# Filler matmuls between the attention steps, a scale that carries gamma, and weight splits in steps on GpSimd

## The edit

`pe_fill` puts matmuls that nobody reads into the bank of the next transposes, once that bank is free: in layer 1 one after the text logits and one after the first image logits of each pair, and four more in the first pair; in layer 2 two at each of these places, four more in the first pair, and two between the second and the third tile's transposes. GpSimd's factor of the deviation is no longer a constant but `dev_scale`, which VectorE makes once from gamma as `(T - 1) ** -0.5 / max(|gamma|, 1e-30)`. The second weights are split in nine steps an expert: expert 0's and two thirds of expert 1's one step after each deviation, the residual's bias in three parts after the last three, then the rest of expert 1 and expert 2; expert 3's wait until the experts' input has been split (`x2T_lo_ready`).

```diff
@@ -58,11 +58,13 @@
 GH = HEADS // GROUPS
 HW = 32
 BIG = -1.0e30
+TINY = 1.0e-30
 EPS = 1e-5
 NCONV = 5
 GELU_TABLES = "gelu_and_others"
 LOG_TABLES = "natural_log_exp_and_others"
 PE_TAPS = 2
+FILL_FRONT, FILL_STEP = 4, ((1, 1, 0), (2, 2, 2))
 FILL_FIRST, FILL_TAPS, FILL_AFTER = 4, 4, 5
 
 
@@ -681,10 +685,10 @@
             else:
                 pe.wait_ge(dve_turned, NL - first + u + 1)
 
-        def pe_turn_probs(pe, s, u):
+        def pe_wait_turn_bank(pe, s, u):
 
             banks = T_BANKS[s]
-            bank, n = banks[u % len(banks)], tile_rows(u)
+            bank = banks[u % len(banks)]
             if u >= len(banks):
                 pe_wait_turned(pe, s, u - len(banks))
             elif bank in Q_BANKS[s]:
@@ -694,6 +698,16 @@
             elif bank == TEXT_V_BANKS[s]:
 
                 pe.wait_ge(v_ready, 1)
+            return bank
+
+        def pe_fill(pe, s, u, n):
+
+            if n and u < NL:
+                pe_keep_clock(pe_wait_turn_bank(pe, s, u), n)
+
+        def pe_turn_probs(pe, s, u):
+
+            bank, n = pe_wait_turn_bank(pe, s, u), tile_rows(u)
             pair, tile = divmod(u, TILES)
             pe.wait_ge(p_ready, NL * s + cell_count(pair, IMAGE_CELL if tile == IMAGES else TEXT_SECOND))
             for c in range(PBLOCKS):
@@ -721,14 +735,18 @@
                 elif s:
                     pe_values_of_texts(1, 0)
                     pe_values_of_texts(1, 1).then_inc(v_psum, 1)
+                pe_fill(pe, s, TILES * pair, FILL_STEP[s][0] + (0 if pair else FILL_FRONT))
                 if after < PAIRS:
                     pe_image_logits(pe, s, after, 0)
+                    pe_fill(pe, s, TILES * pair, FILL_STEP[s][1])
                 if pair in (2, 4):
                     pe_mix(pe, s, pair // 2 - 1, 0)
                 pe_turn_probs(pe, s, TILES * pair)
                 if after < PAIRS:
                     pe_image_logits(pe, s, after, 1)
                 pe_turn_probs(pe, s, TILES * pair + 1)
+                if after < PAIRS:
+                    pe_fill(pe, s, TILES * pair + 2, FILL_STEP[s][2])
                 if s and pair == 1:
 
                     pe.wait_ge(v_ready, 3)
@@ -1226,7 +1244,7 @@
             z = cell_pair(zfactor, pair, cell)
             pool.wait_ge(squares_ready, cell_count(pair, cell))
             ch.link(nc.gpsimd.tensor_tensor(z, z, half_power[:], ALU.pow))
-            nc.gpsimd.tensor_scalar(z, z, (T - 1) ** -0.5, EPS / HD ** -0.5, ALU.mult, ALU.add).then_inc(dev_ready, 1)
+            nc.gpsimd.tensor_scalar(z, z, dev_scale[:], EPS / HD ** -0.5, ALU.mult, ALU.add).then_inc(dev_ready, 1)
 
         def dve_factor(dve, ch, pair, cell):
 
@@ -1235,6 +1253,14 @@
             ch.link(nc.vector.reciprocal(z, z))
             nc.vector.tensor_tensor(cell_pair(zbias, pair, cell), cell_pair(mx, pair, cell), z, ALU.mult).then_inc(zbias_ready, 1)
 
+        def dve_scale_of_deviation(dve, ch):
+
+            dve.wait_ge(ld_late, 16)
+            ch.link(nc.vector.tensor_scalar(dev_scale[:], gamma, -1.0, TINY, ALU.mult, ALU.max))
+            ch.link(nc.vector.tensor_tensor(dev_scale[:], dev_scale[:], gamma, ALU.max))
+            ch.link(nc.vector.reciprocal(dev_scale[:], dev_scale[:]))
+            nc.vector.tensor_scalar(dev_scale[:], dev_scale[:], (T - 1) ** -0.5, None, ALU.mult).then_inc(scale_ready, 1)
+
         def dve_attention(dve, ch, s):
             def values_summed(g):
                 dve.wait_ge(pv_psum, GROUPS * s + g + 1)
@@ -1254,6 +1280,8 @@
 
             for cell in (TEXT_FIRST, TEXT_SECOND, IMAGE_CELL):
                 maxima(0, cell)
+            if s == 0:
+                dve_scale_of_deviation(dve, ch)
             for cell in (TEXT_FIRST, TEXT_SECOND, IMAGE_CELL):
                 factor(0, cell)
             for pair in range(PAIRS):
@@ -1558,25 +1586,42 @@
                             ch.link(ins)
                     ins.then_inc(w_split, 1)
                     pool.wait_ge(w_split, half + 1)
+                def second_step(e, k):
+
+                    at, part_ = divmod(k, 3)
+                    m = slice(FT * e + 2 * at, FT * e + 2 * at + 2)
+                    if part_ == 0:
+                        return nc.gpsimd.tensor_copy(w2_parts[:, m, 0:D], w2[:, m, :])
+                    if part_ == 1:
+                        return nc.gpsimd.tensor_tensor(w2_parts[:, m, D:D + DB], w2[:, m, 128:D], w2_parts[:, m, 128:D], ALU.subtract)
+                    return nc.gpsimd.tensor_tensor(w2_parts[:, m, D + DB:2 * D], w2[:, m, 0:128], w2_parts[:, m, 0:128], ALU.subtract)
+
+                def second_steps(e, first, end):
+
+                    for k in range(first, end):
+                        ins = second_step(e, k)
+                        if k % 3 == 0 or (k == end - 1 and end < STEPS):
+                            ch.link(ins)
+                    if end == STEPS:
+                        ins.then_inc(w2_split, 1)
+
+                pool.wait_ge(ld_w2, 16)
+                pool.wait_ge(scale_ready, 1)
                 for pair in range(PAIRS):
                     for cell in range(CELLS_A_PAIR):
                         pool_deviation(pool, ch, pair, cell)
-                pool.wait_ge(mean_psum, 1)
-                nc.gpsimd.tensor_tensor(xn[:], xn[:], row(R_BO, 3), ALU.add).then_inc(resb_ready, 1)
-                def second_weights(e):
-
-                    for at in range(FT * e, FT * e + FT, 2):
-                        m = slice(at, at + 2)
-                        ch.link(nc.gpsimd.tensor_copy(w2_parts[:, m, 0:D], w2[:, m, :]))
-                        nc.gpsimd.tensor_tensor(w2_parts[:, m, D:D + DB], w2[:, m, 128:D], w2_parts[:, m, 128:D], ALU.subtract)
-                        ins = nc.gpsimd.tensor_tensor(w2_parts[:, m, D + DB:2 * D], w2[:, m, 0:128], w2_parts[:, m, 0:128],
-                                                      ALU.subtract)
-                    ins.then_inc(w2_split, 1)
-
-
-                pool.wait_ge(l_psum, 2 * NL)
-                pool.wait_ge(ld_w2, 16)
-                second_weights(0)
+                        k = CELLS_A_PAIR * pair + cell
+                        if k < STEPS:
+                            second_steps(0, k, k + 1)
+                        elif k < NL - 3:
+                            second_steps(1, k - STEPS, k - STEPS + 1)
+                        else:
+                            i = k - NL + 3
+                            ins = nc.gpsimd.tensor_tensor(xn[:, i, :], xn[:, i, :], rows[:, R_BO, :], ALU.add)
+                            if i == 2:
+                                ins.then_inc(resb_ready, 1)
+                second_steps(1, NL - 3 - STEPS, STEPS)
+                second_steps(2, 0, STEPS)
 
                 pool.wait_ge(res_ready, 2)
                 nc.gpsimd.tensor_copy(pick[:], ident[0:E, 0:E].unsqueeze(2).to_broadcast([E, E, 128]))
@@ -1584,10 +1629,9 @@
                 for t in sumT, oneT:
                     ins = nc.gpsimd.memset(t[:, :, XN:384], 0.0)
                 ins.then_inc(picks_made, 1)
-                second_weights(1)
+                pool.wait_ge(x2T_lo_ready, 2)
+                second_steps(3, 0, STEPS)
                 nc.gpsimd.tensor_tensor(h1[:], h1[:], row(R_L2B, 3), ALU.add).then_inc(resb_ready, 1)
-                for e in range(2, E):
-                    second_weights(e)
 
 
 def _haar():
```

More of the change, by code:

```diff
@@ L85 @@
 LATE = (("spread", 128, (128,)), ("lower", 128, (E * E,)), ("bg", 128, (E,)), ("gate_w", 128, (2, E)),
-        ("b1", 128, (UNITS,)), ("ln1", 128, (2, 2)), ("mean_cols", 128, (3, BC)), ("sum_parts", 2 * E, (E,)), ("b2", 128, (2, E)))
+        ("b1", 128, (UNITS,)), ("ln1", 128, (2, 2)), ("mean_cols", 128, (3, BC)), ("sum_parts", 2 * E, (E,)), ("b2", 128, (2, E)), ("gamma", 128, (1,)))
 TILES, PAIRS = 3, HEADS // 2
@@ L118 @@
 PIECE = 256
+STEPS = 3 * FT // 2
 def _columns(consts):
@@ L166, in build @@
         ident, heads = _parts(early, EARLY)
-        spread, lower, bg, gate_w, b1, ln1, mean_cols, sum_parts, b2 = _parts(late, LATE)
+        spread, lower, bg, gate_w, b1, ln1, mean_cols, sum_parts, b2, gamma = _parts(late, LATE)
+        dev_scale = sb("dev_scale", [128, 1])
         ident_bf = sb("ident_bf", [128, 128], BF16)
@@ L293, in build @@
             sem(n) for n in "pv_psum o_ready den_psum inv_ready on_ready pr_psum res_ready resb_ready".split())
-        mean_psum, image_psum, xc_ready, squares_ready, dev_ready, zbias_ready = (
-            sem(n) for n in "mean_psum image_psum xc_ready squares_ready dev_ready zbias_ready".split())
+        mean_psum, image_psum, scale_ready, xc_ready, squares_ready, dev_ready, zbias_ready = (
+            sem(n) for n in "mean_psum image_psum scale_ready xc_ready squares_ready dev_ready zbias_ready".split())
         x2_ready, x2T_psum, x2T_ready, x2T_hi_ready, x2T_lo_ready = (
@@ L1681, in _layout @@
     o["lower"] = np.broadcast_to(low.reshape(1, -1), (128, E * E))
+    o["gamma"] = np.full((128, 1), f["L0_ffn_gamma"])
```

## The program it belongs to

```
h = tokenizer(x)                      # patches and wavelets, 5 depthwise + pointwise convolutions, layer norm
h = concat([h, txt])                  # 50 image tokens and 128 text tokens a sample, 192 channels
h = h + attn(layernorm(h))            # layer 1: 12 heads of 16, own token masked, softmax
# ffn(layernorm(h)), layer 2 and the experts:
logits = (Q @ K.T) * hd ** -0.5
z = (logits - mean) / (sqrt(sum((logits - mean)**2) / (T - 1)) + 1e-5)
probs = softmax(gamma * z)
x = layernorm(src + probs @ V @ Wo.T + bo)
gate = softmax(x @ Wg.T + bg);  combine = the two largest of 4
y[e] = relu(x @ W1[e] + b1[e]) @ W2[e] + b2[e]       # 4 experts, 192 -> 768 -> 192
out = h + layernorm(x + sum_e combine[e] * y[e])
```

## Baseline

| what | value |
|---|---|
| median of 3 runs | 229.05 us (228.92 to 229.81) |
| profiled execution, time / span of the slowest core | 230.08 us / 228.3 us |
| spans of cores 0 to 7 | 213.4, 228.3, 228.3, 217.2, 222.3, 224.2, 217.2, 227.4 us |
| their mean granted clocks | 0.906, 0.838, 0.838, 0.876, 0.865, 0.861, 0.876, 0.846 |
| busy on core 2: PE, DVE, ACT, POOL | 90%, 49%, 44%, 39% |
| 13 filler matmuls in a row at full clock | 2.91 us |
| core 2: second layer's first logits, start of its last mix | 108.13 us, 152.57 us |
| GpSimd, means: copy, short and long difference of second weights | 0.58, 0.52, 0.86 us |
| GpSimd, residual with bias, all three tiles at once | 1.40 us |

### Profiler output for the unedited kernel

How to read it: one execution, slowest core, us unless ns; L and a number is a source line. 1 busy time by engine, 2 the same in 40 slices (tenths; PEclk the granted TensorE clock), 3 DMA queues, 4 the chain that set the end, 5 groups by cost and what they waited for, 6 DMA issues and landing times.

```text
span 228.3 us, 3753 instructions; the slowest of 8 cores (213.4 to 228.3 us)
## 1 busy us (share of the span) xinstructions
PE 204.6 (90%) x1355; PEld 143.4 (63%) x1355; DVE 112.5 (49%) x284; ACT 100.2 (44%) x293; POOL 88.3 (39%) x170
## 2 busy tenths in 40 slices
PE   0599999999899997999998998988997999999990
PEld 0599989665535535565564555443545988889980
DVE  0239455415632431351355446572379783446745
ACT  2232523455333214323777737553134566656512
POOL 3099500489882800000433323384099960000000
PEclk9999999999955556999975555555899999999998
DMA  5999960000004054000000000000000000000001
GB/s 119 290 224 273 293 254 0 1 4 0 0 3 138 0 210 207 0 3 0 0 0 3 3 0 0 3 0 0 3 0 0 0 0 3 0 1 0 3 1 48
DMA packets 3100, 11.91 MB, mean 52 GB/s; under 512 B 451, under 2 KB 1418, under 8 KB 2826
## 3 DMA queue, kind: packets, MB, share of 16 engines
q1 hardware_dynamic: 2496, 11.33, 16.4%
q10 hardware_dynamic: 586, 0.35, 0.7%
HBM read 11.40 MB, written 0.27 MB: 51 GB/s over the span
## 4 chain that ended last, share of the span: by engine, by line
PE 74%; DVE 11%; ACT 6%; DMA 3%; issue 3%; POOL 2%; SPq 0%; DVEq 0%; ACTq 0%; POOLq 0%
PE PS L700 9%; PE PS L831 8%; PE PS L854 8%; PE PS L755 6%; PE PS L649 5%; PE PS L631 5%; PE PS L401 3%; PE PS L771 3%; DMA haar<-in_haar 3%; PE PS L764 3%; PE PS L371 2%; PE PS L472 2%; ACT probs L1031 2%; PE PS L360 2%; PE PS L532 2%
## 5 line engine op out<-in xcount | busy, mean ns | idle before, releaser
L700 PE MATMUL PS<-early,probs 128*128 128x128 f32 (+1 forms) x108 | 28.3, 397 | 5.5 <-ACT probs L1031 4.6
L1228 POOL TENSOR_TENSOR zfactor<-zfactor,half_power 128x2 f32<-128x2 f32 x18 | 12.4, 691 | 52.8 <-ACT turned L1053 52.7
L700 PEld LDWEIGHTS PS<-early,probs 128*128 128x128 f32 (+1 forms) x108 | 17.4, 200 | 17.4 <-issue 10.2
L1222 DVE TENSOR_REDUCE mx<-PS 128x2 f32<-128x356 f32 x36 | 18.2, 526 | 20.2 <-PE PS L662 11.0
L1041 DVE COPY turned<-PS 128x384 f32<-128x384 f32 (+1 forms) x30 | 16.3, 547 | 18.4 <-PE PS L700 17.7
L1299 DVE TENSOR_TENSOR hid_lo<-hid,hid_hi 128x370 fp32r<-128x370 f32 x24 | 14.8, 625 | 16.6 <-ACT hid L1104 12.9
L1101 ACT ACTIVATE hid_hi<-PS,late 128x370 fp32r<-128x370 f32 x24 | 13.7, 570 | 19.2 <-PE PS L854 19.2
L831 PE MATMUL PS<-hid_hi,w_parts 128*128 128x370 f32 x72 | 20.4, 337 | 0.2 <-DVE hid_lo L1299 0.2
L755 PE MATMUL PS<-turned,va 128*32 128x178 f32 (+1 forms) x192 | 17.5, 472 | 1.2 <-issue 1.2
L649 PE MATMUL PS<-kT,qT 32*64 32x178 f32 x96 | 17.5, 453 | 0.0
L1031 ACT ACTIVATE probs<-PS,zbias,zfactor 128x178 f32<-128x178 f32 x36 | 16.1, 512 | 1.0 <-DVE zbias L1236 1.0
(11 more groups left out here) (226 smaller groups left out, 424.2 us busy)
## 6 DMA issues: line engine op xcount, KB each, us to landing
w<-in_w SPq DMA_DIRECT2D x1, 2304.0 KB, 10.5
w<-in_w SPq DMA_DIRECT2D x1, 1536.0 KB, 23.0
w<-in_w_rest SPq DMA_DIRECT2D x2, 768.0 KB, 14.2
w_qk<-in_w_qk SPq DMA_DIRECT2D x2, 576.0 KB, 16.6
rows<-in_rows SPq DMA_DIRECT2D x1, 768.0 KB, 18.4
w_pw<-in_w_pw SPq DMA_DIRECT2D x1, 720.0 KB, 15.3
pl_cols<-in_pl_cols SPq DMA_DIRECT2D x1, 576.0 KB, 8.7
pg_cols<-in_pg_cols SPq DMA_DIRECT2D x1, 576.0 KB, 10.7
```

Source lines behind the costliest of these rows:

```text
L700: ins = nc.tensor.transpose(PS[:, bank, 128 * c:128 * c + n], probs[0:n, u % PRING].rearrange("p j t -> p (j t)")[:, 128 * c:128 * c + 128 ...
L1222: nc.vector.tensor_reduce(cell_pair(mx, pair, cell), by_two(bank_of(s, pair, cell)), AX.X, ALU.max, negate=True).then_inc(mx_ready, 1)
```

## Forecast, written ahead of the run

TensorE, mostly at its lower clock in both attention layers, was taken to bound the end. Sum: 229.05 - 11.9 (first layer) - 9.5 (second) - 1 (output projection) + 2 (fillers) = 208.6 us; predicted 208 us, between 201 and 219.

## Timing with the edit

Change in run time: -3.5%.

The kernel after takes 221.52 us, median of six runs (220.94 to 223.79); the kernel before took 229.44 us in the same comparison. The ratio is 0.9652, 95% interval 0.9555 to 0.9749: faster by 3.5%, but slower than the range that was forecast (201 to 219 us). The profiled execution took 223.79 us; its slowest core, core 3, has a span of 222.0 us, while the other seven cores end between 211.4 and 216.3 us.

A forecast was written before the change was run, and what follows sets the result against it.

The forecast's parts named there:

- That the faster side would win, and by the clock: Whole kernel: faster by over 0.5%, chance 0.90, within 0.5% 0.03, slower 0.07; fillers hold TensorE's clock; 208 us.
- First layer, forecast at -11.9 us: First attention layer: clock held; last mix of values starts at 76.14 us on core 0, 88.06 on core 2, so -11.9 us.
- I expect them to hold the clock in both layers on the slowest core: Both attention layers: 15 and 36 filler matmuls in TensorE's short pauses keep the slowest core's clock up; -11.9 and -9.5 us.
- The case named as the other side: Clock falls all the same; 51 fillers at 0.45 us in a pauseless TensorE cost 10 to 20 us, about 240 us; slower 0.07.
- a clock that holds in the first layer alone: Case between the two sides: clock held only in the first attention layer, 217 to 222 us; no chance of its own.
- Second layer at full clock, forecast at -9.5 us: Second attention layer, 44.5 us before: ScalarE limits at 5.0 us a pair, 30 for six, some 5 to start and drain.
- Fillers' time that fits in no pause, forecast at +2 us: TensorE in both attention layers: fillers' own time that does not fit in pauses costs about 2 us.
- The output projection, forecast at -1 us: Output projection behind the second layer's attention: gains about 1 us more with the clock held.
- The split in steps, forecast at -0.5 us behind the layer: GpSimd's split moves into its waits; leaving the layer norm's side is worth 0.5 us, eaten by occasional late deviations.

## Review

### Why the prediction was wrong

The main cause of the measured outcome: the change holds TensorE's clock through the first layer on all cores, but not through the second. In the second of the six pairs of the second layer (pair 1) TensorE still waited 0.53 and 1.16 us for exponentials. Behind that the granted clock of the profiled execution fell to 0.50 on every core, and on the slowest core it stayed there for 36 us, in which TensorE was busy all the time and 22 fillers (matmuls whose result nobody reads) took 11.6 us. The slowest core was not always the same one, but in each of the six executions it had the lowest or nearly the lowest mean clock, 0.913 to 0.925. With 7 more fillers put into those two waits and 5 into the next such wait, the kernel took 211.6 us in place of 221.5, with every core of the profiled execution at a mean clock of 0.990 or more; with the same 12 in other pairs the clock fell at the same wait and the kernel took 218.4 us.

- **That the faster side would win, and by the clock: right.** The forecast was 208 us (201 to 219); measured were 221.52 us, ratio 0.9652. The direction stands, the size does not.
- **First layer, forecast at -11.9 us, from one core that kept its clock beside one that lost it: the mechanism right, the size too large by 2.8 us.** The clock is 1.00 on all cores between 54 and 86 us, and the slowest core reaches the end of the layer 9.1 us sooner (98.0 to 88.8). With fillers in this layer alone, and the second weights split in steps, the kernel took 217.4 us; with the steps and without any fillers 226.5 us, again 9.1 us apart. Most of the excess was in the comparison: the two cores of the kernel before were not in step when both still had the full clock. The same transposes, core 0 and then core 2:

```profile
57.63 0.52 PE L700 MATMUL PS<-early,probs 128*128 128x128 f32 x3 [0.79 <-ACT probs L1031]
...
59.82 0.52 PE L700 MATMUL PS<-early,probs 128*128 128x128 f32 x3 [0.79 <-ACT probs L1031]
```

So 2.2 of the 11.9 us were there before the clock fell, and 9.7 us were the clock's.

- **"I expect them to hold the clock in both layers on the slowest core": this is the step that failed.** It had no support in the second layer, since no core had held the clock there before; fillers in fixed places were taken to fill the waits without a look at how long each wait was. Two fillers of 0.22 us stood ahead of a wait of which 1.16 us remained. On the slowest core the part from the fillers behind the first layer to the sums of the second grew from 55.5 to 64.0 us, while the forecast had it 9.5 us shorter.
- **The case named as the other side, fillers in a TensorE that has no pauses at the low level: it came true, in one layer.** It was priced at 240 us because it was thought of as everywhere or nowhere. Between, the forecast saw 217 to 222 us for a clock that holds in the first layer alone, and yet left its upper part out of the range. The time came out there, in part by chance: the clock held in the first layer alone is 217.4 us, measured with fillers there and none in the second layer, and the 36 fillers of the second layer added some 4 us to that, which the forecast had only in the other case.
- **Second layer at full clock, forecast at -9.5 us: mis-sized.** With 12 more fillers in the three long waits, and the clock held, this part took 51.3 us where the kernel before took 55.5: 4.2 us. From the first logits to the sums it was 41.2 us (98.96 to 140.20), not 35. The estimate took ScalarE's 5.0 us a pair as the pace of all pairs. In that trace the text logits of consecutive pairs start at 110.54, 117.71, 124.10 and 129.98 us, 5.9 to 7.2 us apart. ScalarE was busy for 14.60 of these 19.44 us, and TensorE for 18.94, some 6.6 us of it with fillers. So neither engine was full with needed work; the pace came from the waits of one for the other, and the sum had no term for them.
- **Fillers' time that fits in no pause, forecast at +2 us: right in kind only where the clock holds.** At full clock six fillers left out of one pair shortened it by 0.4 us, though they are 1.3 us long. At the low level 22 fillers took 11.6 us, and this part of the kernel was 7.7 us longer than on the slowest core of a kernel without them (64.0 against 56.3 us), where the clock was low for as long.
- **The output projection, forecast at -1 us: too small.** From the sums to the end, with the second weights split where the kernel before did it (the old split), a core took 74.8 us where its clock came back late and 71.9 us where it had held: 2.9 us.
- **The split in steps, forecast at -0.5 us behind the layer, eaten by now and then a late deviation: mis-sized, both ways.** The end of the kernel behind the sums became shorter by 2.8 us at equal clock (71.9 us with the old split, 69.1 with the new, on cores that held it), because VectorE's layer norm and input split no longer run beside GpSimd's. The Trainium skill, page "SBUF — State Buffer", section "SBUF: two separate sides", says that the port pair which VectorE and GpSimd share is an exclusive lock and no split of the bandwidth: of a GpSimd operation and a VectorE operation in a 2-port mode or with two inputs in SBUF, the one that starts first has it for its whole length. The trace agrees: three groups of VectorE (conversions and scalings with one tensor input, and differences with two) took 5.5 us beside GpSimd and 2.8 us without. Among the deviations, on the other hand, the steps lengthened the two waits for exponentials by 0.36 us (0.80 to 1.16 and 0.96 to 1.33 us), and these are the waits behind which the clock fell: with all fillers and the old split, 15 of 48 cores had a mean clock of 0.990 or more over six executions, with the steps 1 of 48.

Left open: why the clock, once it had fallen in pair 1, stayed low for 36 us on core 3 and came back after about 3 us on core 5; and what the old split would give with its waits filled. With all fillers and the old split, and the waits open, six executions spread from 215.5 to 226.0 us, so the time is not shown to be better than with the steps.

### What to carry to other kernels

Fillers that shall hold the clock are placed by the list of single waits in a trace at full clock, not evenly: three waits left open cost this kernel 10 us, and fillers in a true wait cost nothing. Fillers that cover short waits have to stay: without the 12 of two pairs that had looked full, the kernel took 215.5 us in place of 211.6. Work that is moved onto an engine between two steps of such a chain lengthens the waits, here by 0.36 us, and with them the chance that the clock falls. At the low level every filler is on the path of an engine that is busy throughout, so a half-filled layer can be worse than one with none (221.5 against 217.4 us). And when the slowest of eight cores sets the time, the gain is read on that core: the fastest core of the profiled execution had 211.4 us, the slowest 222.0.

### What the runs showed of the hardware beyond that

The granted clock did not follow from the length of a wait alone. In the full change core 5 fell a second time behind a wait of 1.33 us, and core 2 kept 1.00 behind a wait of 1.32 us at the same instruction. Nor did it follow from the busy share in the records: core 3 stayed at 0.50 for 36 us with TensorE busy in all 36.00, and with ten fillers in pair 2 it returned after some 10 us. The Trainium skill, page "TensorE: Matmul & The Clock Gate", section "Part 1: The HAM clock gate (the "warmup" mystery)", puts it as "the default state is throttled, and activity releases the throttle"; that the clock returned during those runs of fillers agrees, while the 36 us on core 3 show that a full busy row in the profile does not promise its return. The same section says of the gate's window that "it doesn't reset when your kernel starts"; that the same wait ended differently on cores 2 and 5 would fit this, but no run shows that this is the reason.

A GpSimd tensor_scalar on 128x2 elements whose factor is read from a tile took 266 ns a time in the kernel after, against 192 ns with a constant before: about 0.07 us more in each of the 18 deviations.
